# A two-layer macaron transformer on eight cores: x left in place between stages, four buffers for ternary pieces, first loads moved

### What does this kernel compute?

```python
def _L0_ffn_ref(x, ...):                       # coupling stage
    gf = _global_net(x.mean(axis=1, keepdims=True), ...)
    out = x
    for _ in range(3):
        tf = _coupling_net(out, ...)           # 1024 -> 1024 -> 512 -> 256 -> 1
        combined = 0.7 * gf + 0.3 * tf
        out = out + (0.1 + adaptive_range * (combined - 0.5) * 2.0) * _twist(out)
    return out
def _L1_ffn_ref(x, W_fc, ln_w, ln_b, W_proj):  # ternary weights
    h = _gelu(einsum(x, absmean(W_fc)))        # absmean: sign(w/g) * min(round(|w|/g), 1), g = mean|w|
    return einsum(layernorm(h, ln_w, ln_b), absmean(W_proj))

x = x + 0.5 * _L0_ffn_ref(_layernorm(x), ...)  # "ffn0a"
x = x + _L0_attn_ref(_layernorm(x), ...)       # "attn0": one head of width 1024, causal
x = x + 0.5 * _L0_ffn_ref(_layernorm(x), ...)  # "ffn0b"
x = x + 0.5 * _L1_ffn_ref(_layernorm(x), ...)  # "ffn1a"
x = x + _L1_attn_ref(_layernorm(x), ...)       # "attn1": 16 heads, rotary
x = x + 0.5 * _L1_ffn_ref(_layernorm(x), ...)  # "ffn1b"
```

### What was edited?

- The first attention casts and normalises from the tiles f0fx0 to f0fx3, in which the first coupling stage left its result, and doesn't load xs_a again for this. The weights a0wv and a0wo move to the places of a0wq and a0wk and are loaded when the product of those two is done.
- qout has four buffers and four semaphores.
- The first group of x for the second coupling stage is loaded within the first attention into a tile of its own (f0xtC), and cn1 is loaded when the last output product is done.
- The first feed-forward takes its first group from f0fx0 in place; its weights wfcq are loaded from GpSimd's queue, from the last mixing step of the coupling stage on, and several tiles move.

```diff
+        at("f0xtC", [128, NCH, GRP], F32, off=r1 + 64 * K)
...
-        at("a0wv", [128, NCH, D], BF16, off=r1 + 32 * K)
-        at("a0wo", [128, NCH, D], BF16, off=r1 + 48 * K)
+        at("a0wv", [128, NCH, D], BF16, off=r1 + 96 * K)
+        at("a0wo", [128, NCH, D], BF16, off=r1 + 112 * K)
...
-            at(f"a0xt{i}", [128, NCH, GRP], F32, off=r1 + (144 + 16 * i) * K)
+            at(f"qout{2 + i}", [128, 1024], FP8, off=r1 + (174 + i) * K)
...
     def sp_ffn0(self, call):
         for t in range(NGRP):
-            if t >= 2:
+            if call == "b" and t == 0:
+                continue
+            if t == 3 or t == 2 and call == "a":
                 Q.wait_ge(s["lx_n"].sem, s["lx_n"].at(call, 0 if t == 2 else 2, "x", 3))
...
     def sp_a0(self):
-        for t in range(NGRP):
-            if t >= 2:
-                Q.wait_ge(s["lx_n"].sem, s["lx_n"].at(t - 2, "x", 3))
-            Q.dma_start(sb[f"a0xt{t % 2}"], src[:, :, t * GRP:(t + 1) * GRP]).then_inc(*s[f"f0xl{t}"].dma())
-        Q.wait_ge(s["lx_n"].sem, s["lx_n"].at(2, "x", 3))
-        Q.wait_ge(s["lx_n"].sem, s["lx_n"].at(3, "x", 3))
...
+            if n == 112:
+                Q.wait_ge(s["a0mm"].sem, s["a0mm"].at("vt", 3, 7))
+                Q.wait_ge(s["a0st"].sem, s["a0st"].at(0))
+                Q.dma_start(sb["f0xtC"], d["xs_b"].rearrange("(c p) t -> p c t", p=128)[:, :, 0:GRP]).then_inc(*s["f0xl0"].dma("b"))
...
         self.pool_a0_weights("qk")
+        G.wait_ge(s["a0mm"].sem, s["a0mm"].at("g", 15))
+        self.pool_a0_weights("vo")
     def pool_a0(self):
-        self.pool_a0_weights("vo")
...
+            if t == 3:
+                G.wait_ge(s["a0pv"].sem, s["a0pv"].at(3, 7))
+                G.dma_start(sb["cn1"], d["cn_w1"].rearrange("(c p) m -> p c m", p=128)).then_inc(*s["f0w_cn1"].dma("b"))
             G.wait_ge(s["a0res"].sem, s["a0res"].at(t, 7))
...
     def act_a0(self):
+        S.wait_ge(s["lx_n"].sem, s["lx_n"].at(2, "x", 3))
         for i in range(16):
             self.act_a0_ring(sb["a0Wvo"][:, i // 2, (i % 2) * 512:(i % 2) * 512 + 512], "v", i)
             if i == 1:
-                S.wait_ge(s["lx_n"].sem, s["lx_n"].at(2, "x", 3))
-                S.wait_ge(s["lx_n"].sem, s["lx_n"].at(3, "x", 3))
                 for n in range(3):
                     self.act_a0_absload(n)
...
         self.act_a0_norm(0)
+        S.wait_ge(s["lx_n"].sem, s["lx_n"].at(3, "x", 3))
         self.act_a0_v(0)
...
     def dve_a0_cast(self, t):
-        V.wait_ge(s[f"f0xl{t}"].sem, s[f"f0xl{t}"].at())
-        V.tensor_copy(sb["a0xb"], sb[f"a0xt{t % 2}"]).then_inc(*s["lx_b"].up(t))
+        V.tensor_copy(sb["a0xb"], sb[f"f0fx{t}"]).then_inc(*s["lx_b"].up(t))
...
     def dve_quant(self, count):
             if n >= 66:
-                V.wait_ge(s[f"qst{n % 2}"].sem, s[f"qst{n % 2}"].at(n - 2))
                 V.wait_ge(s["qout"].sem, s["qout"].at(n - 2))
+            if n >= 68:
+                V.wait_ge(s[f"qst{n % 4}"].sem, s[f"qst{n % 4}"].at(n - 4))
...
     def pool_a1_early(self):
-        for sig in ("f1gs", "f1accs", "f1q"):
+        for sig in ("f1gs", "f1accs", "f1accq"):
...
     def sp_ffn1(self, call):
-        load(0)
-        if call == "a":
-            self.f1_wfc(Q, call)
+        if call == "b":
+            load(0)
         Q.dma_start(sb["wprq"], d["wprq_d"].rearrange("(c p) m -> p c m", p=128)).then_inc(*s["f1wp"].dma(call))
...
+    def f1_xt(self, call, t):
+        return self.sb["f0fx0" if call == "a" and t == 0 else f"xt{t % 2}"]
...
     def pool(self):
             elif ph == "ffn0b":
                 self.pool_ffn0_weights("b")
+                G.wait_ge(self.s["f0pre"].sem, self.s["f0pre"].at("b", 11, 3))
+                self.f1_wfc(G, "a")
```

More of the change, by code:

```diff
@@ L306, in alloc @@
             at(f"lnx{i}", [128, NCH, GRP], BF16, off=r1 + 8 * i * K)
[L307 to L310, removed]
+            at(f"xt{i}", [128, NCH, GRP], F32, off=r1 + (134 - 16 * i) * K)
+        at("wprq", [128, 32, D], FP8, off=r1 + 16 * K)
+        at("gs", [128, 32, GRP], BF16, off=r1 + 48 * K)
         at("wcols", [128, 32, 4], BF16, off=so["a1tri"])
-        at("wfcq", [128, NCH, 4096], FP8, off=r1 + 88 * K)
+        at("wfcq", [128, NCH, 4096], FP8, off=r1 + 80 * K)
         for i in range(4):
[L314 to L320, removed]
+            at(f"g{i}", [128, 2, GRP], BF16, off=r1 + (150 + 2 * i) * K)
+            at(f"gsq{i}", [128, 2, GRP], BF16, off=r1 + (158 + 2 * i) * K)
+        at("accs", [128, 2, GRP], F32, off=r1 + 166 * K)
+        at("accq", [128, 2, GRP], F32, off=r1 + 170 * K)
+        for n, o in (("hmu", 112), ("hinv", 114), ("ep1", 116), ("ep2", 190)):
+            at(n, [128, GRP], F32, off=r1 + o * K)
+        at("xb", [128, NCH, GRP], BF16, off=r1 + 174 * K)
+        at("xsq", [128, NCH, GRP], BF16, off=r1 + 182 * K)
         at("bvst", [1, D], F32, off=r1)
-        for w, o in (("q", 0), ("k", 88), ("v", 104)):
+        for w, o in (("q", 0), ("k", 80), ("v", 96)):
             at("a1w" + w, [128, NCH, D], BF16, off=r1 + o * K)
@@ L333, in alloc @@
             at(f"a1P{i}", [128, 2, GRP], BF16, off=r1 + (174 + 2 * i) * K)
-        for i, o in enumerate((80, 82, 84, 86, 120, 122, 124, 126)):
-            at(f"a1wo{i}", [128, NCH, 128], BF16, off=r1 + o * K)
+        for i in range(NCH):
+            at(f"a1wo{i}", [128, NCH, 128], BF16, off=r1 + (112 + 2 * i) * K)
         at("a1pvc", [128, GRP], F32, off=r1 + 188 * K)
@@ L385, in pool_ffn0_weights @@
         s, G, sb, d = self.s, self.G, self.sb, self.d
-        for w, t in (("cn_w1", "cn1"), ("cn_w2", "cn2"), ("cn_w3", "cn3"), ("gc_w1", "gc1t"), ("gc_w2", "gc2t")):
+        for w, t in (("cn_w1", "cn1"),) * (call == "a") + (("cn_w2", "cn2"), ("cn_w3", "cn3"), ("gc_w1", "gc1t"), ("gc_w2", "gc2t")):
             G.dma_start(sb[t], d[w].rearrange("(c p) m -> p c m", p=128)).then_inc(*s["f0w_" + t].dma(call))
@@ L405, in f0_src, with f0_xt @@
         return self.d["xT"] if call == "a" else self.d["xs_b"]
-    def f0_xt(self, t):
+    def f0_xt(self, call, t):
+        if t == 0 and call == "b":
+            return self.sb["f0xtC"]
         return self.sb["f0xtB" if t == 1 else "f0xtA"]
@@ L414, in sp_ffn0 @@
         for t in range(NGRP):
-            if t >= 2:
+            if call == "b" and t == 0:
+                continue
+            if t == 3 or t == 2 and call == "a":
                 Q.wait_ge(s["lx_n"].sem, s["lx_n"].at(call, 0 if t == 2 else 2, "x", 3))
-            Q.dma_start(self.f0_xt(t), src[:, :, t * GRP:(t + 1) * GRP]).then_inc(*s[f"f0xl{t}"].dma(call))
+            Q.dma_start(self.f0_xt(call, t), src[:, :, t * GRP:(t + 1) * GRP]).then_inc(*s[f"f0xl{t}"].dma(call))
         for t in range(NGRP):
@@ L716, in dve_f0_cast @@
             V.wait_ge(s["lx_sq"].sem, s["lx_sq"].at(call, t - 1, 3))
-        V.tensor_copy(sb["f0xb"], self.f0_xt(t)).then_inc(*s["lx_b"].up(call, t))
+        V.tensor_copy(sb["f0xb"], self.f0_xt(call, t)).then_inc(*s["lx_b"].up(call, t))
     def dve_f0_rows_ln(self, call, t):
@@ L729, in dve_f0_xn @@
         s, V, sb = self.s, self.V, self.sb
-        xn, xt = sb["xn"][:, :, t * GRP:(t + 1) * GRP], self.f0_xt(t)
+        xn, xt = sb["xn"][:, :, t * GRP:(t + 1) * GRP], self.f0_xt(call, t)
         V.wait_ge(s["lx_inv"].sem, s["lx_inv"].at(call, t))
@@ L896, in sp_a0 @@
         s, Q, sb, d = self.s, self.Q, self.sb, self.d
-        src = d["xs_a"].rearrange("(c p) t -> p c t", p=128)
-        for t in range(NGRP):
-            if t >= 2:
-                Q.wait_ge(s["lx_n"].sem, s["lx_n"].at(t - 2, "x", 3))
-            Q.dma_start(sb[f"a0xt{t % 2}"], src[:, :, t * GRP:(t + 1) * GRP]).then_inc(*s[f"f0xl{t}"].dma())
-        Q.wait_ge(s["lx_n"].sem, s["lx_n"].at(2, "x", 3))
-        Q.wait_ge(s["lx_n"].sem, s["lx_n"].at(3, "x", 3))
         Q.dma_start(sb["tri"], d["tri"].ap()).then_inc(*s["a0tri"].dma())
@@ L955, in pool_a0 @@
                 G.wait_ge(s["qout"].sem, s["qout"].at(n))
-                G.dma_start(d[("wfcq_d", "wprq_d")[w]].rearrange("(c p) m -> p c m", p=128)[:, c, m0:m0 + 1024], sb[f"qout{n % 2}"]).then_inc(*s[f"qst{n % 2}"].dma(n))
+                G.dma_start(d[("wfcq_d", "wprq_d")[w]].rearrange("(c p) m -> p c m", p=128)[:, c, m0:m0 + 1024], sb[f"qout{n % 4}"]).then_inc(*s[f"qst{n % 4}"].dma(n))
                 n += 1
+            if t == 3:
+                G.wait_ge(s["a0pv"].sem, s["a0pv"].at(3, 7))
+                G.dma_start(sb["cn1"], d["cn_w1"].rearrange("(c p) m -> p c m", p=128)).then_inc(*s["f0w_cn1"].dma("b"))
             G.wait_ge(s["a0res"].sem, s["a0res"].at(t, 7))
@@ L962, in pool_a0 @@
             G.wait_ge(s["qout"].sem, s["qout"].at(n))
-            G.dma_start(d[("wfcq_d", "wprq_d")[w]].rearrange("(c p) m -> p c m", p=128)[:, c, m0:m0 + 1024], sb[f"qout{n % 2}"]).then_inc(*s[f"qst{n % 2}"].dma(n))
+            G.dma_start(d[("wfcq_d", "wprq_d")[w]].rearrange("(c p) m -> p c m", p=128)[:, c, m0:m0 + 1024], sb[f"qout{n % 4}"]).then_inc(*s[f"qst{n % 4}"].dma(n))
```

(20 more changed lines are left out.)

### What did one profiled run look like?

One profiled execution on the slowest core, in us unless ns is written; L12 is line 12 of the kernel. 1 busy time (PEld: TensorE's weight loads), 2 busy tenths in 40 slices (PEclk: granted clock), 3 DMA queues, 4 the chain that ended last, 5 costly groups with the idle time before them and its releaser, 6 DMA issues.

```text
span 3112.2 us, 34410 instructions; the slowest of 8 cores (3081.0 to 3112.2 us)
## 1 busy us (share of the span) xinstructions
PE 2406.0 (77%) x11482; PEld 1009.1 (32%) x11482; DVE 1571.3 (50%) x2385; ACT 1299.1 (42%) x1823; POOL 73.1 (2%) x109
## 2 busy tenths in 40 slices
PE   3888446656763888529999997878777884999998
PEld 1333112222331333214444443323222221444443
DVE  3527934145554435857557545634333112855854
ACT  2437324542211436414325313646566891432531
POOL 0000000001111000000000001000000000000000
PEclk8999777878886999869999998889899997999999
DMA  7000763766657000360101064020200205010000
GB/s 144 27 28 10 191 178 122 239 236 192 204 181 185 29 28 1 135 216 1 54 10 45 28 115 68 7 72 1 68 1 1 75 18 166 1 55 21 35 28 27
DMA packets 125773, 252.14 MB, mean 81 GB/s; under 512 B 16419, under 2 KB 39075, under 8 KB 125604
## 3 DMA queue, kind: packets, MB, share of 16 engines
q1 hardware_dynamic: 79892, 156.61, 15.8%
q0 software_dynamic: 36496, 59.78, 9.3%
q10 hardware_dynamic: 9216, 33.56, 3.3%
HBM read 221.61 MB, written 58.72 MB: 90 GB/s over the span
## 4 chain that ended last, share of the span: by engine, by line
PE 54%; DMA 15%; DVE 13%; ACT 10%; issue 7%; SPq 0%; ACTq 0%; DVEq 0%; POOLq 0%; POOL 0%
PE pbig L1852 14%; PE pb L1870 9%; PE pbig L1870 5%; ACT a1P L1602 5%; PE pb L1453 4%; PE pbig L461 3%; PE pbig L464 3%; PE pb L1544 2%; PE pb L1495 2%; DMA cn<-cn_w 2%; DMA qst<-wfcT 2%; DMA qst<-wprT 2%; DMA xs_a<-a1xr 2%; DMA a0xt<-xs_a 2%; DMA wprq_d<-qout 2%
## 5 line engine op out<-in xcount | busy, mean ns | idle before, releaser
L1852 PE MATMUL pbig<-lnx,wfcq 128*128 128x512 bf16 x2048 | 447.7, 382 | 18.5 <-DVE lnx L1966 18.5
L1602 ACT ACTIVATE a1P<-pbig,a1neg 128x1024 bf16<-128x1024 f32 (+1 forms) x320 | 309.9, 983 | 198.4 <-PE pbig L1524 194.1
L1852 PEld LDWEIGHTS pbig<-lnx,wfcq 128*128 128x128 fp8e4 x2048 | 201.1, 98 | 264.1 <-issue 25.2
L1870 PE MATMUL pb<-gs,wprq 128*128 128x512 bf16 x1280 | 280.2, 379 | 0.0
L1922 ACT ACTIVATE g<-pbig 128x512 bf16<-128x512 f32 x256 | 152.2, 597 | 150.7 <-PE pbig L1852 150.6
L1544 PE MATMUL pb<-a1P,a1v 128*64 128x512 bf16 (+3 forms) x640 | 124.1, 376 | 112.7 <-ACT a1P L1602 51.1
L1997 DVE TENSOR_TENSOR accq<-accq,gsq 128x1024 f32<-128x1024 f32 x120 | 146.9, 1224 | 56.2 <-ACT gsq L1909 56.2
L1870 PEld LDWEIGHTS pb<-gs,wprq 128*128 128x128 fp8e4 x1280 | 125.2, 98 | 153.7 <-issue 4.6
L461 PE MATMUL pbig<-xn,cn 128*128 128x512 bf16 x512 | 128.7, 397 | 54.8 <-DVE xn L739 33.4
L1870 PE MATMUL pbig<-gs,wprq 128*128 128x512 bf16 x768 | 170.9, 381 | 0.0
L1992 DVE TENSOR_TENSOR accs<-accs,g 128x1024 f32<-128x1024 f32 x120 | 146.3, 1219 | 0.0
(11 more groups left out here) (267 smaller groups left out, 3674.5 us busy)
## 6 DMA issues: line engine op xcount, KB each, us to landing
xs_a<-f0fx SPq DMA_DIRECT2D x8, 2048.0 KB, 7.2
qst<-wfcT ACTq DMA_DIRECT2D x32, 512.0 KB, 5.4
qst<-wfcT SPq DMA_DIRECT2D x32, 512.0 KB, 6.5
qst<-wprT ACTq DMA_DIRECT2D x32, 512.0 KB, 7.5
qst<-wprT SPq DMA_DIRECT2D x32, 512.0 KB, 4.1
xt<-xs_a SPq DMA_DIRECT2D x8, 2048.0 KB, 8.7
f0fx<-xT SPq DMA_DIRECT2D x4, 2048.0 KB, 10.9
a0xt<-xs_a SPq DMA_DIRECT2D x4, 2048.0 KB, 12.1
```

The costliest lines, as they stand in the source:

```text
L1602: S.activation(sb[f"a1P{i % 4}"][:, :, o:GRP], src, AF.Exp, bias=sb["a1neg"][:, t % 2, p:p + 1], scale=0.125).then_inc(*s["a1exp"].up(i))
L1852: i = T.matmul(fcb[m % 3], sb["wfcq"][:, c, m * 128:(m + 1) * 128], lnx[:, c, :], start=(c == 0), stop=(c == 7))
L1870: i = T.matmul(prb[m % 3], sb["wprq"][:, c, m * 128:(m + 1) * 128], sb["gs"][:, c, :], start=(c == 0), stop=(c == 31))
```

### How long did it take before?

| | us |
|---|---|
| median of the timed runs | 3109.25 |
| lowest | 3106.88 |
| the profiled execution, its own time | 3113.83 |
| its span, the slowest core | 3112.2 |
| TensorE busy in the span | 2406.0 (77%) |
| VectorE busy | 1571.3 (50%) |
| ScalarE busy | 1299.1 (42%) |
| share of DMA in the chain that ended last | 15% |

### Did it help?

New time over old: 0.9832, so faster.

| | before | after |
|---|---|---|
| median of the timed runs, us | 3109.25 | 3056.03 |
| profiled execution, own time, us | 3113.83 | 3056.50 |
| its span, slowest core, us | 3112.2 | 3055.0 |
| granted clock of that core | 0.900 | 0.907 |

The ratio to the kernel before is 0.9832, with a 95% interval from 0.9804 to 0.9861: 1.7% faster, some 52 us. Forecast were 83 us and the range 2998 to 3058. The time lies just within that range, but the gain is under two thirds of the one forecast, and "faster by over 2%", given a chance of 0.83, didn't come about. The two profiled executions lie 57.2 us apart in their spans, not 52, since that of the kernel before took 3113.83 us, over 4 us more than its median. Ratios here leave out disturbed executions, which some medians contain.

The account below looks back on a forecast made before the run. Where the change acts, TensorE was taken to wait for loads and for VectorE. Gains of 32, 30, 20 and 10 us sum to 92; less 9 for clock and colliding transfers, that gave 3026 us, range 2998 to 3058.

Parts of the forecast that it names:

- faster by over 2%: Whole kernel: the outcome that the change makes it faster by more than 2%, given a chance of 0.83.
- The first attention's new entry: First attention, entry: x already in place and ScalarE's scans not waiting for the fourth group, together 32 us.
- can follow the fence at about 415.3: First attention, entry: with x in place the first cast follows the fence at about 415.3 us instead of 431.15.
- The third cast, counted 28 us earlier: First attention, entry: with periods of about 12.3 us the third cast comes at about 438 us, 28 us earlier.
- The stretch behind the third cast: First attention, entry: ScalarE's scans no longer wait for the fourth group, some 4 us more.
- The ternary pieces: Quantisation within the first attention: four buffers remove VectorE's waits for the stores of wfcq_d, say 30 us.
- half of the pieces would stay bound by their two load slots: Quantisation: up to piece 95 loads have only two slots, so half of the pieces stay nearly as slow.
- The second coupling stage's entry: Second coupling stage, entry: both loads ahead, a cast at 960 us gives xn at about 974 instead of 993.91, 20 us.
- the 1 or 2 us: Second coupling stage's fence: the weight load beside the last stores may cost it 1 or 2 us of the gain.
- The first feed-forward: First feed-forward, entry: the load of xt, 10.31 us on the chain, goes, 10 us.
- The deduction for the clock: Whole kernel: 9 us taken off the gain for a lower granted clock where TensorE idles less and for colliding transfers.
- the strongest way to the other side: First attention: scans bound by a ring of three loads, quantisation by two load slots; half of both gains, 3057 us.

### Why was the prediction right in direction and wrong in size?

VectorE takes one reciprocal for each of the first attention's four groups of tokens; these four points divide that stage in what follows. All stretches are of the profiled cores, core 5 before and after the change, unless medians of the eight cores are named.

**Main cause.** The first attention's new entry was counted at 32 us for x in place and the earlier scans of the weights; the first reciprocal came only 15.9 us earlier. The change also moved the issue of two loads, a0wv and a0wo, ahead of the fence on GpSimd's queue, and GpSimd's fence begins with a drain. In the trace the drain holds the chain for 27.09 us and ends 0.4 us after a0wo has landed; all engines stand at the fence meanwhile, and the first cast moves from 431.15 to 443.67 us instead of to 415.3. With the fence signalled first and the loads issued behind the signal, and nothing else changed, the ratio to the kernel before fell from 0.9832 to 0.9742, 28 us. The failed step is the sentence that the first cast "can follow the fence at about 415.3": it took the fence as fixed, while the two loads, named at the end of the same paragraph, moved to the other side of it. That the loads start at the same time as before was right (415.61 against 415.36 us), and that they are there for their product too; what the fence does with them in flight wasn't asked. The trace of the kernel before could have told: there GpSimd, with two loads of 2 MB in flight, stood 39.3 us in the same fence's drain, until 384.1 us, 0.3 us after the last had landed, unseen because the others came to the fence only at 415.

**The mechanism behind that term was right, and its size nearly so.** With the drain out of the way, the stretch from the end of the product of a0wq and a0wk (its last eviction) to the first reciprocal has a median of 214.7 us over the eight cores, against 252.1 in the kernel before: 37 us, where 32 were counted. The third cast, counted 28 us earlier, comes 28 us earlier in it (23.0 us behind that product in place of 50.6, medians again), with a period of 12.9 us where 12.3 were counted. The stretch behind the third cast, counted 4 us shorter, is some 10 us shorter, and that term was too small. One part of it is seen on core 5 of the changed kernel: ScalarE issues its first scan load at 508.44 us, where it had waited for the fourth group until 516.5. What gave the rest of it isn't shown.

**The ternary pieces: right.** Four buffers in place of two were counted at 30 us; the three stretches between reciprocals gave 28.0 us (30.0 by the medians), and with two buffers put back alone the kernel was 33 us slower. That half of the pieces would stay bound by their two load slots is what the trace shows: ahead of the second reciprocal 27.2 us of waits for stores became 26.9 us of waits for loads, and only 0.8 us were gained. The later stretches gave 17.3 and 9.9 us.

**The second coupling stage's entry: 8.2 us, not 20.** The first cast was put at 10 us behind the issue of the last store of the first attention, and "1 or 2 us" were set aside for the load of cn1, the coupling net's first weight, beside it. It came 22.9 us behind. The load of cn1 was issued 0.9 us ahead of the store, on the same queue; the store took 20.7 us in place of 7.9, and GpSimd waited for it before its short drain. So the term that failed here is the 1 or 2 us, which were 13. With the load issued behind the stores, that store landed in 10.2 us, but GpSimd's drain then holds the fence until cn1 has landed, to 23.8 us. And with SyncE signalling in its place, the fence opens at 10.6 us, but cn1 then shares the DMA engines with the loads that start behind the fence, lands after 27.1 us, and xn, the normalised group, is only 1.9 us earlier. By these traces the entry is bound by the transfers between the last result and xn, 2 MB of store and 2 MB of weights, and in the last case others too; moving the fence alone doesn't shorten them. With only the load of cn1 put back behind the fence xn came 43.5 us behind the store, as before the change (43.9), so x loaded ahead alone gave nothing.

The Trainium skill ("DMA: Bandwidth & Descriptors", Queues, rings and completion order) says that each DMA engine takes its queues in turn, packet by packet. By that rule a load on another queue slows one in flight, and the two landing times of cn1, 21.3 us and 27.1 us with x loaded on SyncE's queue beside it, agree; as other weights started on cn1's own queue too, they don't prove it.

**The first feed-forward: nearly right.** The 10.31 us of xt left the chain, and the stretch from xn of the second coupling stage to the first product fell by 8.0 us.

**The deduction for the clock: wrong in sign, small.** 9 us were taken off for a lower granted clock where TensorE idles less, and for colliding transfers. The runs show no lower clock where TensorE idles less: the mean granted clock of core 5 rose from 0.900 to 0.907, and in the stretches ahead of the third and fourth reciprocal, where TensorE idles less than before, it rose from 0.89 to 0.94 and from 0.78 to 0.87. The stretch behind the feed-forward's first product is 2.8 us longer on core 5, and by the medians of the eight cores it is unchanged (1721.7 and 1721.9 us). The deduction also stood for transfers that collide. One pair did, cn1 and the last store, and cost the second fence some 13 us; the larger loss, the drain at the first, is of another kind.

In sum, 92 us were counted and 57.2 came between the two profiled spans: 16 us short at the first attention's entry, 12 at the second coupling stage's, 2 at the pieces, 2 at the feed-forward, and 3 lost at the end. The two low bounds worked out as the strongest way to the other side (scans bound by their ring, half of the first two gains) gave 3057 us; that this is close to the measured 3056 is luck, since the quantisation gave its whole gain and the scans weren't what held the entry.

### What carries over to other kernels?

When a transfer is moved ahead of a barrier, ask what the barrier's engine does with transfers in flight: here its drain turned two loads, whose product begins 56 us behind their issue where the signal goes first, into 27 us in which every engine stood, and signalling first and issuing behind the signal gave it all back. Look for it in the trace of the kernel before: a drain that costs nothing there, because the other engines come late, shows what it will cost when the transfers move closer to the fence. An early load takes its bandwidth from whatever is on the path at that moment, so its gain is read from the transfers between the last result and the first use, not from the wait that vanishes. Of a ring with several limits, more buffers at one end only rename the wait where the other end is as slow.

### What did the runs show of the hardware?

- GpSimd's drain lasted until transfers issued from its own queue had landed: 27.6 us behind two loads of 2 MB, ending at 443.57 us where the last landed at 443.2; 39.3 us for two loads of 2 MB in the kernel before, ending at 384.1 with the last landed at 383.8; 13.2 us with cn1 in flight, and 0.6 and 1.8 us with nothing of its own in flight. At that second fence the cast came 23.8 us behind the store with GpSimd's drain against 10.6 us with the signal from SyncE. Whether SyncE's drain would wait for SyncE's own transfers wasn't tried.
- Of two transfers of 2 MB issued 0.9 us apart on GpSimd's queue, the first lands well ahead or takes most of the time that both need: the store landed after 8.5 us when it was first, and after 20.7 us when the load was first.
- A load of 2 MB took 27.1 us in place of 21.3 where other loads started 9 us behind its issue: x on SyncE's queue, and further weights on its own.
